# A gated cross-attention and expert block on one core: the four expert-weight transfers are issued from inside the attention loop, and GpSimd's order behind the weight splits is changed

### What does this kernel compute?

```python
x = x + tanh(g_xattn[0]) * attention_16_heads(layernorm(x), ctx, ctx)   # softmax(q k^T / sqrt(8)) v, then wo
x = x + tanh(g_ffn[0])   * experts(layernorm(x))     # 16 experts, 4 chosen per token out of 2 of 4 groups
#     experts: sum_e weight[e] * (silu(x @ W1[e].T) * (x @ W3[e].T)) @ W2[e].T
x = x + tanh(g_xattn[1]) * attention_1_head(layernorm(x), ctx)
x = x + tanh(g_ffn[1])   * tanh(layernorm(x) @ weight @ aux_weight1 @ aux_weight2 + bias)
```

### Which lines change?

The loop over the four weight transfers, which stood ahead of the attention steps behind waits for the rows of `ks` and `qs` of half 0, becomes a function that ScalarE calls at steps 0, 11, 14 and 18, ahead of its other work of the step; the waits go. On GpSimd the root of half 0's second norm moves from behind all the splits to behind the split of expert 12, and the two additions of the second attention's value bias move from behind the splits of experts 12 and 13 to behind the last split.

```diff
+STEPS_W = (0, 11, 14, 18)
@@ GpSimd
                 split_w(e)
                 if e == 1:
                     add_bias(0, 1)
-                if e in (E - 4, E - 3):
-                    add_bias(1, e - (E - 4))
-            root(2, 0)
+                if e == E - 4:
+                    root(2, 0)
+            for h in range(HALVES):
+                add_bias(1, h)
@@ ScalarE
             act.activation(tg[:, :], gate_sb[:, :], ACT.Tanh).then_inc(tg_ready, 1)
-            for n in range(2):
-                act.wait_ge(rows_in[n], 16 * len(Q_PARTS))
-            for c, (lo, hi) in enumerate(CHUNKS):
+            def load_weights(c):
+                lo, hi = CHUNKS[c]
                 act.dma_start(w_raw[:, lo:hi, :], w_big[:, lo:hi, :]).then_inc(raw_in[c], 16)
+
@@
             for step in range(STEPS):
+                if step in STEPS_W:
+                    load_weights(STEPS_W.index(step))
                 if step == STEP_REST + 1:
                     second_part(3)
```

### What does the profiler show before the change?

How to read it: one execution, slowest core, us unless ns; L and a number is a source line. 1 busy time by engine, 2 the same in 40 slices (tenths; PEclk the granted TensorE clock), 3 DMA queues, 4 the chain that set the end, 5 groups by cost and what they waited for, 6 DMA issues and landing times.

```text
span 183.1 us, 3213 instructions
## 1 busy us (share of the span) xinstructions
PE 155.6 (85%) x1046; PEld 101.9 (56%) x1046; DVE 128.2 (70%) x336; ACT 92.8 (51%) x183; POOL 87.1 (48%) x89
## 2 busy tenths in 40 slices
PE   7756991999999898674999969999999999689873
PEld 2222551544546554443888647688888878266541
DVE  6763592878888485188679697667788767497962
ACT  3254351677778561532648625556556464713421
POOL 8354178999972000252553655466566555032030
PEclk9999998599999957997899999999999999957997
DMA  3967999400000000733244231425334310000003
GB/s 128 314 178 200 275 354 309 80 6 3 6 2 6 0 4 7 188 98 116 61 108 109 62 137 54 157 94 130 128 119 112 125 60 4 0 0 0 0 0 115
DMA packets 12175, 17.61 MB, mean 96 GB/s; under 512 B 1744, under 2 KB 7008, under 8 KB 12160
## 3 DMA queue, kind: packets, MB, share of 16 engines
q1 hardware_dynamic: 11584, 14.27, 27.5%
q10 hardware_dynamic: 576, 3.15, 5.2%
HBM read 13.61 MB, written 0.59 MB: 78 GB/s over the span
## 4 chain that ended last, share of the span: by engine, by line
PE 54%; DVE 15%; DMA 8%; ACT 7%; issue 7%; POOL 5%; POOLq 0%; SPq 0%; DVEq 0%; ACTq 0%
PE ps L673 6%; PE ps L675 6%; PE ps L674 6%; PE ps L743 4%; POOL stage L416 4%; DMA qs<-negm_low 4%; PE ps L700 4%; PE ps L786 3%; PE ps L789 3%; PE ps L787 3%; PE ps L727 3%; DVE xn L917 2%; PE ps L633 2%; DMA web_sb<-web_dram 2%; DVE ps L1008 2%
## 5 line engine op out<-in xcount | busy, mean ns | idle before, releaser
L416 POOL TENSOR_TENSOR stage<-stage,web_sb 128x512 f32<-128x512 f32 x32 | 41.2, 1290 | 51.9 <-ACT stage L494 34.0
L1000 DVE TENSOR_TENSOR hl<-ps,hh 128x512 fp32r<-128x512 f32 x32 | 22.1, 690 | 16.5 <-ACT hh L488 16.2
L673 PE MATMUL ps<-xh,wh 128*128 128x512 f32 x64 | 27.3, 427 | 6.7 <-DVE hl L1000 5.4
L488 ACT ACTIVATE hh<-ps 128x512 fp32r<-128x512 f32 x32 | 19.1, 597 | 24.8 <-DVE ps L1008 24.8
L1072 DVE TENSOR_REDUCE negm<-ps 128x4 f32<-128x512 f32 x32 | 21.7, 686 | 11.3 <-PE ps L700 10.5
L494 ACT ACTIVATE stage<-ps,bcol 128x512 f32<-128x512 f32 x32 | 22.0, 687 | 11.2 <-PE ps L675 11.1
L675 PE MATMUL ps<-xh,wl 128*128 128x512 f32 x64 | 25.5, 398 | 0.0
L674 PE MATMUL ps<-xl,wh 128*128 128x512 f32 x64 | 25.3, 396 | 0.0
L1008 DVE SCALAR_TENSOR_TENSOR ps<-ps,bcol,stage 128x512 f32<-128x512 f32 x32 | 24.1, 753 | 1.7 <-POOL stage L416 1.5
L516 ACT ACTIVATE pe<-ps 128x512 f32<-128x512 f32 x32 | 19.0, 597 | 11.1 <-PE ps L727 9.7
L366 POOL TENSOR_TENSOR rstd<-var_eps,minus_half 128x4 f32<-128x4 f32 (+1 forms) x10 | 8.9, 888 | 25.3 <-DVE var_eps L912 25.3
(11 more groups left out here) (130 smaller groups left out, 254.1 us busy)
## 6 DMA issues: line engine op xcount, KB each, us to landing
web_sb<-web_dram SPq DMA_DIRECT2D x32, 256.0 KB, 3.3
w_raw<-w_big ACTq DMA_DIRECT2D x4, 768.0 KB, 8.6
ks<-parts SPq DMA_DIRECT2D x12, 128.0 KB, 2.4
qs<-parts SPq DMA_DIRECT2D x12, 128.0 KB, 4.5
wb<-w_b SPq DMA_DIRECT2D x1, 528.0 KB, 6.2
x<-x SPq DMA_DIRECT2D x2, 256.0 KB, 4.0
ctx_sb<-ctx_t SPq DMA_DIRECT2D x2, 256.0 KB, 5.0
row_sb<-rows SPq DMA_DIRECT2D x1, 256.0 KB, 6.4
```

The costliest lines, as they stand in the source:

```text
L416: pool.tensor_tensor(sw[:, u % SRING, :], sw[:, u % SRING, :], web[:, u % WEB, :], ALU.mult).then_inc(sw_done, 1)
L488: act.activation(hh[:, w, :], ps[:, c_bank(u), :], ACT.Copy).then_inc(hi_done, 1)
L673: pe_.matmul(ps[:, bank, :], wh[:, e, cols], xh[:, half(h)], start=True, stop=False)
L1000: dve.tensor_tensor(hl[:, u % HRING, :], ps[:, c_bank(u), :], hh[:, u % HRING, :].bitcast(F32), ALU.subtract).then_inc(lo_done, 1)
```

### How long did it take before?

| | |
|---|---|
| time, median of 3 runs | 187.64 us (187.22 to 189.34) |
| the profiled execution, its own time / its span | 184.85 us / 183.1 us |
| mean granted TensorE clock | 0.928 of full speed |
| busy share: TensorE, VectorE, ScalarE, GpSimd | 85%, 70%, 51%, 48% |
| chain that ended last, by engine | TensorE 54%, VectorE 15%, DMA 8%, ScalarE 7%, issue 7%, GpSimd 5% |
| of it, the placing of the maxima, `qs<-negm_low` | 4% |
| `w_raw<-w_big`, 4 transfers of 768 KB | 8.6 us from issue to landing, median |
| `qs<-parts`, 12 transfers of 128 KB | 4.5 us from issue to landing, median |

### What happened to the run time?

Change in run time: +2.6%.

| | before | after |
|---|---|---|
| median | 187.43 us (185.53 to 189.34, 4 runs) | 192.22 us (189.76 to 194.7, 4 runs) |
| profiled execution: time / span / clock | 184.85 / 183.1 us / 0.928 | 189.76 / 188.0 us / 0.902 |

The kernel became slower: ratio 1.026, 95% interval 1.017 to 1.035.

A forecast was written before the change was run, and what follows sets the result against it. The prediction took a transfer to hold the start of the attention: 187.6 - 3.7 (idle time) - 1.0 (clock) + 0.7 (slower transfers) = 183.6 us. It forecast 183.5 us, with 181.5 to 186.2 us for 8 times in 10.

The forecast's parts named there:

- The root stands behind split 12 in time; the later splits and both biases finish long before the expert products need them.: On GpSimd: free at 54.1 us, root wanted at about 53.7 us; the new order was given no cost.
- The whole 3.7 us of step 9's stall go: TensorE before step 9's transposed scores: sequence 0's maxima land by about 26.5 us, removing all 3.7 us of idle time.
- About 0.4 us, because the maxima of sequence 1 meet the transfer of step 11.: In the attention: sequence 1's maxima queue behind 768 KB of rows and meet that transfer, a loss of about 0.4 us.
- The clock should not fall; 1.0 us.: TensorE's granted clock behind step 9's idle time: four or five steps at 0.2 us or more each, 1.0 us gained.
- About 0.3 us, because the first transfer runs beside the last query rows.: At the start of the attention: first weight transfer now runs beside half 0's last query rows, costing about 0.3 us.
- The way to the other side that I named: Query rows and maxima of sequences 1 and 2 each 2 us late, idle time and low clock only moved: about 190 us.

### Why was the prediction wrong?

I forecast 183.5 us, faster by 2%; the kernel took 192.2 us against 187.4 us, slower by 2.6%. The main cause of the loss is GpSimd's new order; the win that should have stood against it was eaten by where the weight transfers were put. With the root of half 0's second norm ahead of the last three splits, these splits run beside VectorE's normalisation of half 0, which is on the path, and hold it up: four VectorE instructions took 3.11 us in place of 1.12 us. TensorE idled 1.82 us for them, its granted clock over 60 to 80 us was 0.57 in place of 0.83, and 2.1 us of delay at 62 us had become 4.1 us at 75 us. Ahead of that overlap the changed kernel was only 0.3 us late. The new order alone, with the transfers as before, made the kernel 1.9% slower (1.3 to 2.5%). The transfers alone made it 1.2% slower (0.5 to 2.0%); the intervals overlap, so that the order weighs more rests on the profiles.

- *"The root stands behind split 12 in time; the later splits and both biases finish long before the expert products need them."* This step failed: it put the new order at no cost, and it is what turned the change into a loss. The root was in time (GpSimd had idled 7.89 us before it) and the splits were early enough, but I asked only when GpSimd's results are needed, not what VectorE does while GpSimd works. In the kernel before GpSimd was idle from 54.1 us until the root and did nothing from the root to 76.6 us; that idle time was worth something. With the new order kept but GpSimd held until the normalisation was done, the four instructions took 1.11 us again. The Trainium skill, page "SBUF — State Buffer", section "Who interferes with whom", says that a VectorE instruction with one SBUF source in a two-port mode (`tensor_scalar` can enter one), or with two SBUF inputs against a GpSimd instruction that reads SBUF, shares a port pair with GpSimd: whichever starts first holds it for its whole instruction, and the other waits. The trace agrees: the normalisations, which end with a GpSimd subtraction, at 3.11 us, and, where GpSimd's postponed work met the routing, two VectorE instructions with two SBUF inputs at 1.30 and 1.19 us in place of 0.22 and 0.23 us, which end with GpSimd's additions of the value bias. How far the low clock of 60 to 80 us belongs to this step is less sure: with the transfers alone it was 0.74.
- *"The whole 3.7 us of step 9's stall go"* (TensorE's idle time before the first transposed scores). Right for that step: it went whole, and the first exponential came 3.1 us earlier although 1.0 us had been lost ahead of step 0 to a low clock in that execution. It didn't last (next point).
- *"About 0.4 us, because the maxima of sequence 1 meet the transfer of step 11."* Mis-sized, by about 3 us. They took 4.39 us to land; TensorE stood 3.08 us at step 13 and 0.54 us at step 21, where the transfer of step 18 met sequence 3's (3.93 us). With the transfers moved to steps 14, 20 and 24 the placing took 1.61 us. I had taken the 3 MB in one go for the cause of the slow landing; one piece of 768 KB at the wrong moment is enough for 4 us. With the transfers alone changed, half 0 reached its second norm at 57.48 us in place of 57.44 us: the forecast 4 us had shrunk to nothing.
- *"The clock should not fall; 1.0 us."* Wrong: behind the new stall it was 0.66 over 35 to 40 us. The low stretch moved with the stall, somewhat shorter than before (0.54 over 30 to 35 us and 0.77 over 35 to 40 us).
- *"About 0.3 us, because the first transfer runs beside the last query rows."* Too small in some executions. Freed of its wait, ScalarE issued it at 15.6 to 16.7 us rather than at 18.3 us. Where that was at 15.6 and 15.8 us, the last query row's placing took 6.1 to 6.2 us to land in place of 2.4 us, and step 0 started 3.4 and 3.6 us late; at 16.7 us it did no harm. With the wait put back, step 0 started at 18.05 us; the median, 2.6% over the kernel before, was not better for it. Which of the changed kernel's own unprofiled runs had that delay isn't known.
- *The way to the other side that I named* (query rows 2 us late, maxima late, idle time and low clock only moved on, 190 us) describes the transfers' part in kind; I gave it too little weight, and GpSimd's part was not in it.

With three edits together (the wait for the rows put back, transfers at steps 0, 14, 20 and 24, GpSimd held until the normalisation is done) the kernel took 186.08 us against 185.99 us, ratio 0.997 (0.991 to 1.002). So the loss is gone, but the 4 us forecast do not appear: GpSimd's last split and its two additions of the value bias, which now come late, slow the routing by about 2.3 us, and in the profiled execution the attention started 1.9 us late at a low clock. How much would be left without these two was not tried; nor were the value biases ever put back to their old place alone.

### What carries over to other kernels?

Before moving work of GpSimd to where it is "free", lay VectorE's timeline beside it: if VectorE is on the path there, idle GpSimd time is part of the tuning. A wait for a transfer is removed only when every later small transfer has been held against the new issue times, in microseconds rather than in steps, since an engine that loses a wait also issues earlier. A stall moved a few steps on is not a stall removed: here it took back nearly all that was won, in idle time and in granted clock.

### What did the runs show of the hardware?

- A 4 KB placing on SyncE's queue took 1.6 us to land with no weight transfer beside it, 3.5 to 4.5 us beside one of 768 KB on ScalarE's queue, and 7.2 and 8.2 us beside all four.
- A 768 KB transfer issued 1 us earlier (at 15.6 us, not 16.7 us) lengthened the landing of one 128 KB placing on the other queue from 2.5 to 6.2 us.
- VectorE's 128x64 comparison with two SBUF inputs went from 0.22 us to 1.30 us beside GpSimd's 128x512 addition (1.25 us), and ended with it; a reduction with one input, just ahead of it and beside GpSimd's subtraction, took its usual 0.22 us.
- Four 128x128 fp32 `tensor_scalar` instructions of VectorE took 1.12 us with GpSimd idle and 3.11 us beside its cast and subtraction of 128x384.
